# A vision-transformer kernel on one core: the key mask as one product of two broadcast tensors, routing bits one turn later, and the mix ahead of the scores on TensorE

### What is the reference?

```python
# window attention, "tok" (the one named "ffn" has the same core, with 12 heads of 16 too)
qkv = (y @ qkv_w + qkv_b).reshape(B, nW, WIN, 3, NH, dh)
q, k, v = (qkv[:, :, :, 0], qkv[:, :, :, 1], qkv[:, :, :, 2])
scores = jnp.einsum('bwqhd,bwkhd->bwhqk', q, k) * dh ** (-0.5)
a = jax.nn.softmax(scores, axis=-1)
o = jnp.einsum('bwhqk,bwkhd->bwqhd', a, v).reshape(B, N, D)
return o @ proj_w + proj_b
...
# router: bits per token
e = _gelu(_ln(x, r_ln_g, r_ln_b) @ r_in_w.T + r_in_b)
g = jnp.mean(e[:, RESERVE:, :], axis=1, keepdims=True)
f = jnp.concatenate([e, jnp.broadcast_to(g, e.shape)], axis=-1)
h1 = _gelu(f @ r_o1_w.T + r_o1_b)
h2 = _gelu(h1 @ r_o2_w.T + r_o2_b)
logits = (h2 @ r_o3_w.T + r_o3_b).reshape(B, N, BS, 2)
hard = jax.nn.one_hot(jnp.argmax(logits, axis=-1), 2, dtype=x.dtype)
bits = hard[..., 1]          # token 0 of a sequence gets (0, 1) for each: bit set
...
h = x + bits[:, :, 0:1] * o
out = h + bits[:, :, 1:2] * ff
```

### What was edited?

The mask is made by two tensor-by-tensor products with the mask broadcast along the keys and the keys along the two heads (one operation for each third-pair `c`), in place of two products with a scalar per partition. In the window stages the tensor engine's mix comes before the scores. In the router the bits of a group are computed one turn later, after the variance in place of at the turn's end, and are stored one turn later.

```diff
@@ tensor engine, window stages
+                    if tile(i, L_PV) is not None:
+                        mix(i, tile(i, L_PV))
                     if tile(i, L_S) is not None:
                         scores(tile(i, L_S))
-                    if tile(i, L_PV) is not None:
-                        mix(i, tile(i, L_PV))
                     if part_of(i, 0) is not None:
                         project_qk01(part_of(i, 0))
@@ GpSimd, window stages
-                        for hh in range(2):
-                            pool.tensor_scalar(kmask[:, j % 2, :, hh, :], k[:, j % 2, :, :], w["head_mask"][:, hh:hh + 1], None,
+                        for c in range(2):
+                            pool.tensor_tensor(kmask[:, j % 2, c, :, :], k[:, j % 2, c, :].unsqueeze(1).to_broadcast([HALF, 2, PART]),
+                                               w["head_mask"][:, :].unsqueeze(2).to_broadcast([HALF, 2, PART]),
                                                ALU.mult).then_inc(masked, 1)
@@ SyncE, router
-                    if active(4):
-                        wait(sp, route_step, RS * (i - 3))
-                        sp.dma_start(bits_dram[i - 4], route[:, :, :]).then_inc(bits_stored, 16)
-
-                sweep(sp, GROUPS, 4, turn)
+                    if active(5):
+                        wait(sp, route_step, RS * (i - 4))
+                        sp.dma_start(bits_dram[i - 5], route[:, :, :]).then_inc(bits_stored, 16)
+
+                sweep(sp, GROUPS, 5, turn)
@@ VectorE, router: this block moves from the end of the turn to behind the variance
                         dve.tensor_scalar(vare[:, :], mv[:, :, 1], EPS, None, ALU.add).then_inc(varied, 1)
+                    if active(5):
+
+                        n = RS * (i - 5)
+                        wait(dve, l_mm, i - 4)
+                        wait(dve, bits_stored, 16 * (i - 5))
+                        dve.tensor_copy(logits[:, :, :], ps_l[:, 0:TILES * 2 * BITS].rearrange("p (t l) -> p t l", t=TILES)).then_inc(route_step, 1)
...
+                        dve.tensor_copy(route[:, :, 2], beat[:, :, 1]).then_inc(route_step, 1)
                     if active(3):
                         wait(dve, e_ready, i - 2)
...
-                    if active(4):
-
-                        n = RS * (i - 4)
-                        wait(dve, l_mm, i - 3)
-                        wait(dve, bits_stored, 16 * (i - 4))
...
-                sweep(dve, GROUPS, 4, turn)
+                sweep(dve, GROUPS, 5, turn)
```

More of the change, by code:

```diff
@@ L1675, in turn @@
                         dve.tensor_scalar(vare[:, :], mv[:, :, 1], EPS, None, ALU.add).then_inc(varied, 1)
+                    if active(5):
[3 more added lines that the diff above has]
+                        dve.tensor_copy(logits[:, :, :], ps_l[:, 0:TILES * 2 * BITS].rearrange("p (t l) -> p t l", t=TILES)).then_inc(route_step, 1)
+                        wait(dve, route_step, n + 1)
+                        pairs = logits[:, :, :].rearrange("p t (b l) -> p t b l", l=2)
+                        dve.tensor_tensor(beat[:, :, :], pairs[:, :, :, 1], pairs[:, :, :, 0], ALU.is_gt).then_inc(route_step, 1)
+                        wait(dve, route_step, n + 2)
+                        dve.tensor_scalar(route[:, :, 0:BITS], beat[:, :, :], w["first_token"][:, 0:1], None, ALU.max).then_inc(route_step, 1)
+                        wait(dve, route_step, n + 3)
+                        dve.tensor_tensor(both[:, :], route[:, :, 0], route[:, :, 1], ALU.mult).then_inc(route_step, 1)
+                        wait(dve, route_step, n + 4)
+                        dve.tensor_tensor(route[:, :, 3], route[:, :, 1], both[:, :], ALU.subtract).then_inc(route_step, 1)
+                        dve.tensor_tensor(route[:, :, 4], route[:, :, 0], both[:, :], ALU.subtract).then_inc(route_step, 1)
+                        dve.scalar_tensor_tensor(beat[:, :, 0], route[:, :, 0], -1.0, route[:, :, 1], ALU.mult, ALU.subtract).then_inc(select_step, 1)
+                        wait(dve, select_step, 2 * (i - 5) + 1)
+                        dve.scalar_tensor_tensor(beat[:, :, 1], beat[:, :, 0], 1.0, both[:, :], ALU.add, ALU.add).then_inc(select_step, 1)
+                        wait(dve, select_step, 2 * (i - 5) + 2)
+                        dve.tensor_copy(route[:, :, 2], beat[:, :, 1]).then_inc(route_step, 1)
                     if active(3):
```

### Where does the old version spend its time?

How to read it: one execution, slowest core, us unless ns; L and a number is a source line. 1 busy time by engine, 2 the same in 40 slices (tenths; PEclk the granted TensorE clock), 3 DMA queues, 4 the chain that set the end, 5 groups by cost and what they waited for, 6 DMA issues and landing times. The chain is left out here.

```text
span 1244.3 us, 27903 instructions
## 1 busy us (share of the span) xinstructions
PE 1117.8 (90%) x10028; PEld 928.3 (75%) x10028; DVE 704.2 (57%) x1650; ACT 592.8 (48%) x1121; POOL 441.9 (36%) x581
## 2 busy tenths in 40 slices
PE   7999999789898899977999997887789887999997
PEld 7999998677777788864555554654677776899997
DVE  3332342077776264444989896675477774454542
ACT  0333324177775244423666665554577763333231
POOL 2132111167776011123445443210577772011010
PEclk8999999799998899987999999799699999999999
DMA  9723312123221111110111111553223312232221
GB/s 258 211 90 121 120 63 76 38 65 90 79 78 46 45 39 51 51 39 23 31 38 35 28 32 55 168 179 119 75 79 95 89 54 65 53 87 68 52 78 40
DMA packets 107895, 96.57 MB, mean 78 GB/s; under 512 B 21014, under 2 KB 101465, under 8 KB 106778
## 3 DMA queue, kind: packets, MB, share of 16 engines
q1 hardware_dynamic: 101402, 89.02, 24.6%
q10 hardware_dynamic: 6400, 6.29, 1.5%
HBM read 54.26 MB, written 34.73 MB: 72 GB/s over the span
## 5 line engine op out<-in xcount | busy, mean ns | idle before, releaser
L1192 POOL TENSOR_TENSOR cos_probs<-cos_probs,cos_rtotal 128x384 f32<-128x384 f32 x64 | 53.3, 834 | 78.8 <-DVE cos_rtotal L1232 77.9
L212 PE MATMUL patch_ps_patch<-front_patch_w,patch_raw 128*128 128x192 f32 x384 | 69.8, 342 | 7.7 <-DMA patch_raw<-in_patches 7.4
L212 PEld LDWEIGHTS patch_ps_patch<-front_patch_w,patch_raw 128*128 128x128 f32 x384 | 66.4, 201 | 8.7 <-DMA patch_raw<-in_patches 5.9
L212 PE MATMUL last_ps_f<-weights_fc,last_hT 128*128 128x192 f32 x384 | 67.0, 328 | 0.8 <-ACT last_hT L1877 0.8
L1378 ACT ACTIVATE mlp_hT<-mlp_ps_h,weights_ff_b 128x512 f32<-128x512 f32 x48 | 33.1, 689 | 67.4 <-PE mlp_ps_h L245 67.4
L212 PEld LDWEIGHTS last_ps_f<-weights_fc,last_hT 128*128 128x128 f32 x384 | 62.2, 190 | 2.6 <-ACT last_hT L1877 1.7
L212 PE MATMUL mlp_ps_f<-weights_ff,mlp_hT 128*128 128x192 f32 x384 | 63.9, 327 | 0.0
L429 PE MATMUL patch_ps_y<-weights_ff,patch_hT 128*128 128x192 f32 x384 | 63.7, 326 | 0.0
L429 PEld LDWEIGHTS patch_ps_y<-weights_ff,patch_hT 128*128 128x128 f32 x384 | 62.8, 190 | 0.7
L543 DVE SCALAR_TENSOR_TENSOR patch_yT<-patch_ps_h,front_ff_col,patch_yT 128x512 fp32r<-128x512 f32 x8 | 6.0, 751 | 100.4 <-ACT patch_yT L465 100.4
L212 PEld LDWEIGHTS mlp_ps_f<-weights_ff,mlp_hT 128*128 128x128 f32 x384 | 62.2, 190 | 0.3 <-ACT mlp_hT L1378 0.2
(11 more groups left out here) (283 smaller groups left out, 3132.2 us busy)
## 6 DMA issues: line engine op xcount, KB each, us to landing
patch_raw<-in_patches SPq DMA_DIRECT2D x8, 1536.0 KB, 7.9
scratch_y<-patch_yT ACTq DMA_DIRECT2D x16, 384.0 KB, 3.2
weights_part_xs<-scratch_y SPq DMA_DIRECT2D x16, 384.0 KB, 3.1
scratch_zn<-router_znT SPq DMA_DIRECT2D x16, 384.0 KB, 3.1
weights_part_xs<-scratch_zn SPq DMA_DIRECT2D x16, 384.0 KB, 3.1
ffn_res<-scratch_zb SPq DMA_DIRECT2D x16, 200.0 KB, 2.7
scratch_x<-patch_x SPq DMA_DIRECT2D x8, 384.0 KB, 2.9
tok_res<-scratch_x SPq DMA_DIRECT2D x16, 192.0 KB, 2.7
```

What stands on the lines that cost most here:

```text
L212: last = pe.matmul(out, a, b, start=(n == 0), stop=(n == len(lhs) - 1))
L1192: pool.tensor_tensor(probs[:, ring, :, :], probs[:, ring, :, :], rtotal[:, ring % 2, :].unsqueeze(2).to_broadcast([P, HH, SEQ]), ALU.mult) ...
```

### How long did it take before?

| what | value |
| --- | --- |
| time, median of 3 runs (lowest, highest) | 1246.07 us (1245.34, 1247.12) |
| profiled execution: time, span | 1246.12 us, 1244.3 us |
| busy share of the span | PE 90%, PE weight load 75%, VectorE 57%, ScalarE 48%, GpSimd 36% |
| GpSimd, key mask (L814), in each window stage | 32 operations of 1562 ns on 96x512; on the chain that ended last with 4% of the span (ffn stage) |
| GpSimd, probabilities times reciprocals (L833), in each window stage | 32 operations of 1472 ns on 128x768 |
| ffn window stage, starts of the pair of mask operations on the chain of waits | 878.40, 887.30, 897.42, 907.74, 917.12, 926.51, then every 9.38 to 9.40 us up to 1020.43 |
| granted TensorE clock, 890 to 1030 us | 0.98 of full speed |

### Did it help?

New time over old: 1.0292, so slower.

The changed kernel took 1281.39 us (median of 4 runs, 1279.18 to 1292.02), the kernel before beside it 1246.59 us: 2.9% slower, ratio 1.0292, 95% interval 1.0232 to 1.0353. The forecast was 1266 us, range 1252 to 1277.

The account below looks back on a forecast made before the run. The prediction took a loop between PE and ScalarE to set the steady window-stage turns. It summed 1246 + 31 (loop) - 6 (mask) - 5 (router) = 1266 us, range 1252 to 1277.

Parts of the forecast that it names:

- The main cause: Window stages: a loop between PE and ScalarE sets two turns at 9.4 us; scores behind the mix lengthen it, +31 us.
- The terms of the loop: Window stages: +0.68 us in odd turns, +0.5 us in even ones; 1.18 x 26 pairs = +31 us.
- idle time had no price but itself: Window stages: with the mix first, PE idles until the same releases; the sum has no term for its clock.
- the router: Router: bits moved behind the variance fall mostly into the 1.23 us gelu wait; 1.2 us less in four turns, -5 us.
- The mask: Window stages: product 0.98 to 1.05 us, was 1.56; nothing in steady turns, about 3 us a stage elsewhere, -6 us.
- The other side: Mask is the true limit in window stages: 1.0 us per part and router's 5 us go, 1209 us; faster 0.07.

### Why the forecast had the sign and not the size

**The main cause.** The time went where the forecast put it: into a loop between TensorE and ScalarE in the two window stages. An odd turn's mix can't start before ScalarE has copied the transposed probabilities, and an even turn's mix can't start before ScalarE has taken the last part of k out of the bank that the mix writes. Before, the scores ran in those waits and cost nothing. Put behind the mix they run after the release, ahead of the projections that ScalarE needs next. An undisturbed pair of turns took 9.39 us before and takes 10.51 to 10.57 us now. The order alone, with the old mask and the old bits, gave the same pairs and took 1.0241 (1.0218 to 1.0263) times as long as the kernel before, most of the whole 1.0292. In the two profiled executions the longer loop is 29.5 of the 34.4 us by which they differ.

**The terms of the loop: right.** The forecast took 0.68 us for the odd turn and 0.5 us for the even one, 1.18 us a pair. With the mix first in odd turns alone an undisturbed pair took 0.61 us more, and the full swap 1.12 to 1.18 us more. Over 24 steady pairs that is 27.7 us in the traces, and 1.8 us in the first pair with a mix in the tok stage (10.89 us in the run with the order alone, 9.05 before): 29.5 us where 31 was forecast.

**The step that failed: idle time had no price but itself.** The forecast had TensorE idle until the same releases (it does, 1.67 and 0.49 us a pair), and left its clock at full speed, as the steady turns before had it. In the steady part of the changed kernel the granted clock fell to half three times, and a pair then took 12.07 to 12.15 us, 1.6 us more each; the first pair of the tok stage with a mix took 13.64 us where the order alone took 10.89, and the granted clock was 0.50 from 260 to 264 us. That is 4.7 + 2.8 = 7.5 us that the sum did not have. With five extra matmuls in the wait of each odd turn all 24 steady pairs took 10.59 to 10.64 us, and the first took 11.08 us, which speaks for the idle wait as the cause of the falls. It is one trace of each kernel: by total time the filled kernel (ratio 1.0270) can't be told from the full change (1.0292), and its other executions had about the clock of the full change (0.947 to 0.951 against 0.940 to 0.950), so what the clock costs over all executions isn't settled. Before, PE was idle 1.0 to 1.4 us in 10, in pieces of 0.2 to 0.7 us; after, 2.2 us in 10, with pieces of 1.67 us. The Trainium skill, "TensorE: Matmul & The Clock Gate", section "A second HAM failure mode: psum-queue depth-cycling", tells of a kernel in which frequent short idle times between groups of matmuls made the clock swing between its two levels; the trace of the changed kernel agrees, with 0.50 granted from 314 to 316 us in a stage whose longest steady wait was 1.7 us.

**The step that failed: the router.** The forecast moved nine small operations of VectorE, 1.58 us a turn, out of the way of the next group and into a wait of 1.23 us, for 5 us. It left out that they write the tile that the store of the bits before them reads, and that the queue issues that store behind the stores of z and of the turned groups, which come late in its turn. So the moved operations waited for it, 12.0 us in five turns, and the router took 109.9 us where it had taken 109.3. With the bits alone moved the kernel was slower than before (ratio 1.0047, 1.0030 to 1.0064), by more than the 2.4 us that its router lost in the trace; with the store issued ahead of the others the wait fell to 1.4 us, the router took 101.7 us and the kernel 0.9943 (0.9922 to 0.9963) of the time before. The idea was good for 7 us; its store's place took it away, about 6 us against the forecast.

**The mask: right on the loop, too much hoped for outside it.** Its price was forecast at 0.98 to 1.05 us and is 1.04 us (was 1.56). That it would give nothing in steady turns holds: with the mask alone the pair stays at 9.39 us, although the chain of waits before went through the mask in every pair. That chain was a near tie: the scores after the mask ended 0.2 us before the copies that the mix waited for. The forecast gave the mask 6 us in the first and last turns. Alone it gave more by total time (ratio 0.9901, 0.9871 to 0.9931), part of which may be the clock: its executions had a mean granted clock of 0.953 to 0.962, those of the kernel before beside it 0.938 to 0.947. Together with the new order these turns came out 2.5 us shorter, about 1.4 in the tok and 1.1 in the ffn stage. That is what remains after loop and clock are taken off, and it is no more than the 2.3 and 1.9 us by which the two stages differ between executions that leave their code alone (173.2 to 175.5 and 172.5 to 174.4 us), so only one part of it is shown to be the mask's: the first pair of the ffn stage, 7.81 us with the new mask and 8.90 with the old one in the traces of all runs. The ratios don't show a gain either: order alone (1.0241) and bits alone (1.0047) add up to 2.9%, and the full change, which has the faster mask too, is at 2.9%, each to within 0.2 to 0.6%.

**The sum again.** 29.5 (loop) + 7.5 (clock) + 0.6 (router) - 2.5 (first and last turns) - 0.7 (start, MLP and cosine attention, whose code is the same) = 34.4 us, the difference of the two spans. The forecast had 31 + 0 - 5 - 6 = 20. The parts of less than some 3 us are no firmer than the stages themselves: the router, where its code was not changed, took 106.7 to 109.5 us in different runs.

**The other side.** The forecast's way to a faster kernel was that the mask is the true limit, 32 parts of 1.0 us. The run with the mask alone refutes it for the steady turns.

**What stays open.** Why the same idle wait brought three falls of the clock in the full change and more in the run with the swap in odd turns alone (13 of its 24 steady pairs, 30 us in all where the loop gives about 15) isn't settled. Nor is where 5 us of the mask's 12 us lie, which the profiled execution of the run with the mask alone doesn't show; the granted clocks above point to the clock, and whether the mask has a part in it is open.

### What carries over to other kernels?

Ask what an instruction waits for before moving another one behind it: work that runs in front of a wait is free, and the same work behind it is paid in full if the wait closes a loop. When a change adds idle time to TensorE, add a price for its clock, and widen the range toward slower. When a computation is moved later or earlier, move the store that frees its tile along with it, and look up where the queue issues that store.

### What did the runs show of the hardware that was not expected?

- TensorE's clock fell to half in steady turns in which it was busy 78% of the time (mix first in every turn) or 83% (mix first in odd turns alone) and never idle longer than 1.7 us at once. In the profiled executions of the kernel before (busy 86 to 90%) and of the kernel with the filled waits (89%) it did not fall in the steady turns. No run here shows where between them the change lies, or that the busy share is what decides.
- On GpSimd the product of two broadcast tensors on 96x512 took 1037 ns, the product with a scalar per partition on the same shape 1562 ns: the tensor form is the faster one by a third.
- On TensorE the 12 score matmuls of a tile (24 instructions in the trace, 32x64 by 32x128) took 0.61 us of the engine's time in either order: what they cost the kernel went from nothing to all of it by their place alone.
